# Four gated feed-forward blocks on one core: the order of x pairs and weight halves in the load queue, two group sums three tiles later, a one-element gelu first

## The chip, the cores and the metric

The kernel runs on one core of one Trainium2 chip. The metric is the device time of one execution in microseconds (us); lower is better. All times below are in microseconds unless marked ns.

## What is computed

The input x has the shape (2, 8, 512, 256) in float32. Four layers follow each other. Each normalises x over groups, sends it through a two-matrix feed-forward net of its own for each of eight experts, and adds the result to x:

```python
def _gn(v, G=4, eps=1e-05):
    B_, C_, H_, W_ = v.shape
    g = v.reshape(B_, G, C_ // G, H_, W_)
    m = jnp.mean(g, axis=(2, 3, 4), keepdims=True)
    s = jnp.var(g, axis=(2, 3, 4), keepdims=True)
    return ((g - m) / jnp.sqrt(s + eps)).reshape(v.shape)

x = x + _L0_conv_ref(_gn(x), w1, b1, w2, b2)   # gelu (tanh form), with biases
x = x + _L1_conv_ref(_gn(x), wi, wo)           # gelu (exact), no biases
x = x + _L2_conv_ref(_gn(x), wi, wo)           # gelu (exact), no biases
x = x + _L3_conv_ref(_gn(x), w1, b1, w2, b2)   # gelu (tanh form), with biases
```

Each `ref` is `einsum(gelu(einsum(x, w1) + b1), w2) + b2` for each expert, with w1 of 256 x 1024 and w2 of 1024 x 256. One group of the normalisation is two slabs of 512 x 256, which form a pair. Its mean and variance have to be there before any of its values can be normalised.

## The kernel before

**Tiling.** There are 32 groups g (4 layers times 8 experts). Each has two slabs j of 512 tokens and eight blocks k of 128 hidden columns, so 16 tiles; n counts tiles over all groups, and i is n modulo 16. For a tile TensorE runs `hidden(n)`, six matmuls into `hid_ps` (L370 to L372), and `second(n)`, six matmuls into `out_ps` (L385 to L387). Full precision comes from three products of high and low parts: every operand is split into a rounded `hi` and a rest `lo`. The loop on TensorE (L427) runs `second(n - 3)` and then `hidden(n)`. ScalarE makes h_hi with gelu (L457) and writes gelu's full value back to `hid_ps` (L458); the vector engine (DVE) subtracts for h_lo (L558).

**Weights.** w1_raw and w2_raw hold one group's weights, in two halves. `load_half(g, h)` on SP's queue issues one DMA for w1 and one for w2, each behind a wait that POOL has made the low part of what stood in that buffer (w1_ready, w2_ready; L179 and L183). ScalarE rounds a loaded half to `hi` (L463); POOL makes `lo` (L261).

**x.** The sixteen slabs of x come as eight pairs, `load_pair`, eight DMAs each (L190), into three staging places: `blocks` for pairs 0 to 3, two slabs of `resid` for pairs 4 to 6, two slabs of `x0` for pair 7. DVE takes statistics of a slab (`x_statistics`, L496 and L498) and turns it to its final place (`turn_x`, L515), which adds to x_taken; a place can be loaded again after that. The pairs are used in the order 0, 4, 1, 5, 2, 6, 3, 7. From group 0 to group 2 DVE does this among the h_lo instructions, at tile indices written out by hand (L614 to L650); the statistics of pair 2 are asked for in group 1 at i = 4, those of pair 3 in group 2 at i = 4.

**Group sums.** For the first layer the sums over partitions are made by TensorE with two small matmuls, in four jobs. Job 2 belongs to pairs 1 and 5 (groups 2 and 3), job 3 to the last four pairs (groups 4 to 7). `spread_means` sums the means, DVE makes deviations (`x_deviations`, L530 to L541), `spread_vars` (L408) sums them, DVE ends with `x_variances` (L550 to L554), which stand in groups 1 and 3 for jobs 2 and 3. POOL then raises to the power -1/2 (L318) and normalises the slabs of the next group, hi and lo (L268 to L275), and goes on with the low part of that group's first weight halves (L261). POOL does all this in one fixed order.

**Queues.** SP's instruction stream issues nearly all DMAs in the order in which they are written; an instruction that waits holds all behind it.

Of the kernel before, what the change touches and what calls it, by code (L numbers as in the profile page):

```python
# [11 lines left out]
P = 128  # L12
# [17 lines left out]
PER = J * K  # L30
# [3 lines left out]
GELUS = [ACT.Gelu_apprx_tanh, ACT.Gelu, ACT.Gelu, ACT.Gelu_apprx_tanh]  # L34
# [20 lines left out]
def output_slab(g, j):  # L55
    layer, e = divmod(g, E)
    return 2 * e + j if layer in (0, LAYERS - 1) else e + E * j


def conv_layers(nc, x, w1s, b1s, w2s, b2s, out):  # L60
# [7 lines left out]
    with ctx:  # L68
        def sb(name, shape, dt=F32):
            return ctx.enter_context(nc.sbuf_tensor(name, shape, dt))  # L70
# [4 lines left out]
        def sem(name):  # L75
            return ctx.enter_context(nc.semaphore(name))
# [28 lines left out]
        g_var = sb("g_var", [P, 2, 4])  # L105
        g_tot = sb("g_tot", [P, 2, 2])
        minus_half = sb("minus_half", [P, 2, 2])


        early = resid[:, 11, :]  # L110
# [12 lines left out]
        exponent_set = sem("exponent_set")  # L123
# [5 lines left out]
        x_taken = sem("x_taken")  # L129
# [44 lines left out]
        @block.sync  # L174
        def _(sp):
            def load_half(g, h):
                layer, e = divmod(g, E)
                if g > 0:
                    sp.wait_ge(w1_ready, 2 * g - 1 + h)  # L179
                sp.dma_start(w1_raw[:, :, h * HALF * P:(h + 1) * HALF * P],  # L180
                             w1_v[layer][e, :, :, h * HALF * P:(h + 1) * HALF * P]).then_inc(w1_loaded[h], 16)
                if g > 0:
                    sp.wait_ge(w2_ready, 2 * g - 1 + h)  # L183
                sp.dma_start(w2_raw[:, h * HALF:(h + 1) * HALF, :],
                             w2_v[layer][e, :, h * HALF:(h + 1) * HALF, :]).then_inc(w2_loaded[h], 16)

            def load_slab(pair, i):
                place = stage_of[pair][0]
                for q in range(Q):
                    sp.dma_start(stages[place][q * B:(q + 1) * B, i, :, :],  # L190
                                 x_v[2 * pair + i, q, :, :, :]).then_inc(x_loaded[place][i], 16)

            def load_pair(pair):
                for i in range(2):
                    load_slab(pair, i)

            def store(g, j):
                n = J * (g - E * (LAYERS - 1)) + j
                sp.wait_ge(y_turned, n + 1)
                for q in range(Q):  # L200
                    sp.dma_start(out_v[output_slab(g, j), q, :, :, :],
                                 blocks[q * B:(q + 1) * B, j, :, :]).then_inc(y_stored[j], 16)

            load_slab(0, 0)
            load_half(0, 0)
            for i, b in enumerate(b1s):
                sp.dma_start(b1_rows[i * E * K:(i + 1) * E * K, :],
                             b.rearrange("e (k p) -> (e k) p", p=P)).then_inc(bias_loaded, 16)
            for i, b in enumerate(b2s):
                sp.dma_start(b2_rows[i * E:(i + 1) * E, :], b).then_inc(bias_loaded, 16)  # L210
            load_pair(4)
            load_half(0, 1)

            load_half(1, 0)
            load_half(1, 1)

            sp.wait_ge(x_taken, 2)
            load_pair(1)
            sp.wait_ge(x_taken, 4)
            load_pair(5)  # L220
            load_half(2, 0)
            load_half(2, 1)
            sp.wait_ge(x_taken, 6)
            load_pair(2)
            sp.wait_ge(x_taken, 8)
            load_pair(6)
            load_half(3, 0)
            load_half(3, 1)
            sp.wait_ge(x_taken, 10)
            load_pair(3)  # L230

            sp.wait_ge(xn_ready, 3)
            load_pair(7)
            for g in range(4, G):
                load_half(g, 0)
                if g - 2 >= E * (LAYERS - 1):
                    for j in range(J):
                        store(g - 2, j)
                load_half(g, 1)
            for g in (LAST - 1, LAST):  # L240
                for j in range(J):
                    store(g, j)
            for j in range(J):
                sp.wait_ge(y_stored[j], 16 * Q * E)
# [113 lines left out]
        def _(pe):  # L358
            def hidden(n):
                g, j, k = TILES[n]  # L360
                if k == 0:
                    pe.wait_ge(xn_ready, J * g + j + 1)
                if k % HALF == 0 and j == 0:
                    pe.wait_ge(w1_ready, 2 * g + k // HALF + 1)
                cols = slice(k * P, (k + 1) * P)
                o = hid_ps[:, n % LAG, :]
                for c in range(C):
                    toks = slice(c * N, (c + 1) * N)
                    hi, lo = xn_hi[:, g % 2, j, toks], xn_lo[:, g % 2, j, toks]
                    nc.tensor.matmul(o, w1_hi[:, c, cols], hi, start=(c == 0), stop=False)  # L370
                    nc.tensor.matmul(o, w1_hi[:, c, cols], lo, start=False, stop=False)  # L371
                    mm = nc.tensor.matmul(o, w1_lo[:, c, cols], hi, start=False, stop=(c == C - 1))  # L372
                mm.then_inc(hid_done, 1)
# [53 lines left out]
            for n in range(G * PER + LAG):  # L427
                if n >= LAG:
                    second(n - LAG)
                if n < G * PER:  # L430
                    hidden(n)
                if n == 3:
                    spread_means(1)
                if n == 5:
                    spread_vars(1)
                if n == PER - 1:
                    spread_means(2)
                if n == PER + 6:
                    spread_vars(2)
                if n == 3 * PER - 1:  # L440
                    spread_means(3)
                if n == 3 * PER + 6:
                    spread_vars(3)


        @block.scalar
        def _(act):
            def gelu(n):
                g, j, k = TILES[n]
                layer, e = divmod(g, E)  # L450
                bias = 0.0
                if layer in BIASED:
                    at = (BIASED[layer] * E + e) * K + k
                    bias = b1_cols[:, at:at + 1]
                o = hid_ps[:, n % LAG, :]
                act.wait_ge(hid_done, n + 1)
                nc.scalar.activation(h_hi[:, n % LAG, :], o, GELUS[layer], bias=bias)  # L457
                nc.scalar.activation(o, o, GELUS[layer], bias=bias).then_inc(gelu_done, 1)  # L458

            def round_half(g, h, half_of, loaded, rounded):  # L460
                raw, hi, _ = half_of(h)
                act.wait_ge(loaded[h], 16 * (g + 1))
                nc.scalar.activation(hi, raw, ACT.Copy).then_inc(rounded, 1)  # L463

            for q in range(Q):
                act.dma_start(blocks[q * B:(q + 1) * B, 1, :, :], x_v[1, q, :, :, :]).then_inc(x_loaded[0][1], 16)
            round_half(0, 0, w1_half, w1_loaded, w1_rounded)
            round_half(0, 0, w2_half, w2_loaded, w2_rounded)
            act.wait_ge(bias_ready, 1)
            for n in range(G * PER):  # L470
                g, i = divmod(n, PER)
                gelu(n)
                if g == 0 and i == 0:
                    round_half(0, 1, w1_half, w1_loaded, w1_rounded)
                if g == 0 and i == 2:
                    round_half(0, 1, w2_half, w2_loaded, w2_rounded)

                if g > 0 and i == 1:
                    round_half(g, 1, w1_half, w1_loaded, w1_rounded)
                if g > 0 and i == 2:  # L480
                    act.wait_ge(out_done, C * J * g)
                    round_half(g, 1, w2_half, w2_loaded, w2_rounded)
                if g < LAST and i == (12 if g == 0 else 9):
                    act.wait_ge(hid_done, PLACE[g, 1, HALF - 1] + 1)
                    round_half(g + 1, 0, w1_half, w1_loaded, w1_rounded)
                if g < LAST and i == (14 if g == 0 else 11):
                    act.wait_ge(w2_used, g + 1)
                    round_half(g + 1, 0, w2_half, w2_loaded, w2_rounded)
# [3 lines left out]
        def _(dve):  # L492
# [121 lines left out]
            for n in range(G * PER):  # L614
                g, i = divmod(n, PER)
# [30 lines left out]
                        turn_x(m + i - 10)  # L646
                if g in (1, 3) and i == 4:
                    x_deviations(2 + g // 2)
                if g in (1, 3) and i == 9:
                    x_variances(2 + g // 2)  # L650
                if g > 0:
                    if g - 1 > 0 and i == 0:
# [43 lines left out]
```

## Time and profile before

| | us |
|---|---|
| median of 3 runs | 1432.31 (1432.14 to 1433.97) |
| the profiled execution | 1434.23 |
| its span, first to last instruction | 1432.4 |
| TensorE busy | 1413.1 (99%) |
| ScalarE busy | 730.5 (51%) |
| POOL busy | 629.4 (44%) |
| DVE busy | 588.1 (41%) |

The span is what lies between the first and the last instruction in the profile; the execution's own time has 1.8 us around it. A matmul's recorded duration is longer than the distance to the next one's start, since they are pipelined; distances between starts are used below. The profile marks a line of the kernel with L, a queue's issue with a q behind the engine (SPq), and gives in square brackets how long an engine was idle before an instruction and what ended that.

### The profile page before, as it was taken

To read this page: it belongs to the slowest core of one execution; us is meant where nothing else is said; L and a number is where in the kernel's file an instruction comes from. 1 tells how busy PE (TensorE), PEld (TensorE's weight loads), DVE (VectorE), ACT (ScalarE), POOL (GpSimd) and SP (SyncE) were. 2 spreads that over 40 slices of the span, in tenths; PEclk is the share of its full clock that TensorE was granted. 3 is DMA by queue.
4 is the path that set the end of the run, shared out by engine and by line. 5 is a ranking of instruction groups with operands and counts; after the bars stand their busy time and mean duration, and the time that the engine had idled before them with its cause. 6 is when DMAs were issued, how large, how long until landed. Compare 5 with 4: busy or idle time off the path is not lost.

```text
span 1432.4 us, 15954 instructions
## 1 busy us (share of the span) xinstructions
PE 1413.1 (99%) x6229; PEld 1170.2 (82%) x6229; DVE 588.1 (41%) x945; ACT 730.5 (51%) x1156; POOL 629.4 (44%) x401
## 2 busy tenths in 40 slices
PE   7999999999999999999999999999999999999998
PEld 6877888888888888888888888888888888888886
DVE  6756632444433444323444334444334443333443
ACT  3544555555544544545445545445446555555553
POOL 3526254525635354344542545425453473354420
PEclk9999999999999999999999999999999999999999
DMA  7445111111101111111211111111010331332311
GB/s 176 91 89 118 59 31 58 51 38 59 59 30 44 46 59 59 46 44 30 71 48 59 30 51 55 42 59 59 30 59 30 89 87 38 82 88 64 84 30 30
DMA packets 119052, 85.01 MB, mean 59 GB/s; under 512 B 69680, under 2 KB 102592, under 8 KB 118976
## 3 DMA queue, kind: packets, MB, share of 16 engines
q1 hardware_dynamic: 116864, 83.46, 21.3%
q10 hardware_dynamic: 2112, 0.52, 0.3%
q8 instruction: 49, 0.80, 0.2%
q14 instruction: 27, 0.22, 0.1%
HBM read 75.58 MB, written 8.39 MB: 59 GB/s over the span
## 4 chain that ended last, share of the span: by engine, by line
PE 94%; DMA 1%; DVE 1%; ACT 1%; POOLq 1%; POOL 1%; issue 1%; SPq 0%; DVEq 0%; ACTq 0%
PE out_ps L385 16%; PE hid_ps L370 16%; PE out_ps L386 16%; PE out_ps L387 16%; PE hid_ps L372 16%; PE hid_ps L371 16%; DMA blocks<-x 1%; POOL w_lo L261 1%; POOLq L267 0%; SPq L190 0%; ACT w_hi L463 0%; DVE resid L601 0%; ACT hid_ps L458 0%; DVE bn L496 0%; ACT h_hi L457 0%
## 5 line engine op out<-in xcount | busy, mean ns | idle before, releaser
L558 DVE TENSOR_TENSOR h_lo<-hid_ps,h_hi 128x512 fp32r<-128x512 f32 x512 | 353.6, 691 | 803.7 <-ACT hid_ps L458 803.4
L261 POOL TENSOR_TENSOR w_lo<-w_raw,w_hi 128x1024 fp32r<-128x1024 f32 x128 | 309.5, 2423 | 501.4 <-ACT w_hi L463 501.4
L385 PE MATMUL out_ps<-h_hi,w_hi 128*128 128x512 f32 x1024 | 400.0, 391 | 1.3 <-DVE h_lo L558 1.3
L370 PE MATMUL hid_ps<-xn_hi,w_hi 128*128 128x512 f32 x1024 | 399.1, 390 | 1.7 <-DVE xn_lo L605 1.1
L386 PE MATMUL out_ps<-h_lo,w_hi 128*128 128x512 f32 x1024 | 398.9, 390 | 0.0
L372 PE MATMUL hid_ps<-xn_hi,w_lo 128*128 128x512 f32 x1024 | 398.9, 390 | 0.0
L371 PE MATMUL hid_ps<-xn_lo,w_hi 128*128 128x512 f32 x1024 | 398.8, 389 | 0.0
L387 PE MATMUL out_ps<-h_hi,w_lo 128*128 128x512 f32 x1024 | 398.8, 389 | 0.0
L457 ACT ACTIVATE h_hi<-hid_ps,b_cols 128x512 fp32r<-128x512 f32 x256 | 176.7, 690 | 320.6 <-PE hid_ps L372 320.6
L457 ACT ACTIVATE h_hi<-hid_ps 128x512 fp32r<-128x512 f32 x256 | 153.2, 599 | 351.8 <-PE hid_ps L372 351.8
L370 PEld LDWEIGHTS hid_ps<-xn_hi,w_hi 128*128 128x128 f32 x1024 | 192.5, 188 | 42.4 <-DVE xn_lo L605 1.4
L385 PEld LDWEIGHTS out_ps<-h_hi,w_hi 128*128 128x128 f32 x1024 | 192.7, 188 | 42.1 <-DVE h_lo L558 1.3
L387 PEld LDWEIGHTS out_ps<-h_hi,w_lo 128*128 128x128 f32 x1024 | 192.6, 188 | 40.1
L372 PEld LDWEIGHTS hid_ps<-xn_hi,w_lo 128*128 128x128 f32 x1024 | 192.5, 188 | 40.0
L371 PEld LDWEIGHTS hid_ps<-xn_lo,w_hi 128*128 128x128 f32 x1024 | 192.5, 188 | 39.9
L386 PEld LDWEIGHTS out_ps<-h_lo,w_hi 128*128 128x128 f32 x1024 | 192.7, 188 | 39.6
L458 ACT ACTIVATE hid_ps<-hid_ps,b_cols 128x512 f32<-128x512 f32 x256 | 167.3, 654 | 0.0
L275 POOL TENSOR_TENSOR xn_lo<-x_cur,xn_hi 128x1024 fp32r<-128x1024 f32 x63 | 151.5, 2405 | 9.6 <-issue 0.4
L458 ACT ACTIVATE hid_ps<-hid_ps 128x512 f32<-128x512 f32 x256 | 151.9, 593 | 0.0
L463 ACT ACTIVATE w_hi<-w_raw 128x1024 fp32r<-128x1024 f32 x128 | 140.1, 1095 | 6.6 <-DMA w_raw<-w 6.6
L268 POOL TENSOR_SCALAR x_cur<-resid,neg_mean,rstd 128x1024 f32<-128x1024 f32 x56 | 68.1, 1216 | 12.0 <-issue 11.4
L496 DVE BATCH_NORM_STATS2 bn<-resid 128x6 f32<-128x512 f32 x108 | 69.5, 686 | 4.9
(60 smaller groups left out, 313.3 us busy)
## 6 DMA issues: line engine op xcount, KB each, us to landing
w_raw<-w SPq DMA_DIRECT2D x128, 512.0 KB, 4.0
out<-blocks SPq DMA_DIRECT2D x64, 128.0 KB, 2.5
blocks<-x SPq DMA_DIRECT2D x28, 128.0 KB, 4.5
resid<-x SPq DMA_DIRECT2D x24, 128.0 KB, 4.0
x<-x SPq DMA_DIRECT2D x8, 128.0 KB, 4.1
blocks<-x ACTq DMA_DIRECT2D x4, 128.0 KB, 5.1
resid<-b SPq DMA_DIRECT2D x2, 32.0 KB
resid<-b SPq DMA_DIRECT2D x2, 8.0 KB
```

The source lines that it names most:

```text
L261: nc.gpsimd.tensor_tensor(lo, raw, hi.bitcast(F32), ALU.subtract).then_inc(ready, 1)
L275: nc.gpsimd.tensor_tensor(xn_lo[:, g % 2, j, :], x_cur[:, :], xn_hi[:, g % 2, j, :].bitcast(F32), ALU.subtract).then_inc(xn_ready, 1)
L370: nc.tensor.matmul(o, w1_hi[:, c, cols], hi, start=(c == 0), stop=False)
L371: nc.tensor.matmul(o, w1_hi[:, c, cols], lo, start=False, stop=False)
L372: mm = nc.tensor.matmul(o, w1_lo[:, c, cols], hi, start=False, stop=(c == C - 1))
L385: nc.tensor.matmul(o, w2_hi[:, k, c, :], hi, start=(k == 0), stop=False)
L386: nc.tensor.matmul(o, w2_hi[:, k, c, :], lo, start=False, stop=False)
L387: mm = nc.tensor.matmul(o, w2_lo[:, k, c, :], hi, start=False, stop=(k == K - 1))
L457: nc.scalar.activation(h_hi[:, n % LAG, :], o, GELUS[layer], bias=bias)
L458: nc.scalar.activation(o, o, GELUS[layer], bias=bias).then_inc(gelu_done, 1)
L463: nc.scalar.activation(hi, raw, ACT.Copy).then_inc(rounded, 1)
L558: nc.vector.tensor_tensor(h_lo[:, n % LAG, :], hid_ps[:, n % LAG, :], h_hi[:, n % LAG, :].bitcast(F32), ALU.subtract).then_inc(h_ready, 1)
```

## The change

Three edits. In SP's stream, the x pairs 1, 2, 3, 6 and 7 change places with the weight halves of groups 1 to 3: pair 1 goes ahead of half (1,1), pair 5 ahead of both halves of group 2 with pair 2 behind it, pair 6 between these halves, pair 7 and pair 3 (in that order now) ahead of both halves of group 3. The waits of the pairs stay what they were. The sums of jobs 2 and 3 (`spread_vars`) run three tiles later on TensorE, and the variance steps that read them one tile later on DVE, at i = 10 in place of 9. And ScalarE runs a gelu on one element of each partition ahead of its first rounding, behind a wait for a constant that POOL writes at the start.

```diff
+        act_first = sb("act_first", [P, 1])
...
             load_half(1, 0)
-            load_half(1, 1)
-
             sp.wait_ge(x_taken, 2)
             load_pair(1)
+            load_half(1, 1)
             sp.wait_ge(x_taken, 4)
             load_pair(5)
-            load_half(2, 0)
-            load_half(2, 1)
             sp.wait_ge(x_taken, 6)
             load_pair(2)
+            load_half(2, 0)
             sp.wait_ge(x_taken, 8)
             load_pair(6)
+            load_half(2, 1)
+
+            sp.wait_ge(xn_ready, 3)
+            load_pair(7)
+            sp.wait_ge(x_taken, 10)
+            load_pair(3)
             load_half(3, 0)
             load_half(3, 1)
-            sp.wait_ge(x_taken, 10)
-            load_pair(3)
-
-            sp.wait_ge(xn_ready, 3)
-            load_pair(7)
...
-                if n == PER + 6:
+                if n == PER + 9:
                     spread_vars(2)
...
-                if n == 3 * PER + 6:
+                if n == 3 * PER + 9:
                     spread_vars(3)
...
+            act.wait_ge(exponent_set, 1)
+            nc.scalar.activation(act_first[:, :], minus_half[:, 0, 0:1], GELUS[0])
             round_half(0, 0, w1_half, w1_loaded, w1_rounded)
...
-                if g in (1, 3) and i == 9:
+                if g in (1, 3) and i == 10:
                     x_variances(2 + g // 2)
```

## Rows read from the trace of the kernel before

**Rows 1.** Stretches: length, busy time of five engines, granted clock, DMA share, GB/s.

```profile
21.70:43.10 21.40, 20.12 (x88) 16.07 (x88) 16.15 (x34) 12.92 (x19) 10.69 (x6) 1.00 0.64 132
...
82.90:86.50 3.60, 0.22 (x2) 0.01 (x1) 2.31 (x10) 1.24 (x2) 0.00 (x0) 0.92 1.36 213
86.50:92.60 6.10, 6.10 (x15) 4.88 (x16) 3.80 (x7) 0.16 (x1) 0.00 (x0) 0.50 0.79 126
...
142.60:1425.00 1282.40, 1282.40 (x5661) 1062.30 (x5660) 493.79 (x774) 665.02 (x1060) 564.05 (x357) 1.00 0.18 53
```

**Rows 2.** Timeline of TensorE: start, duration, engine, line, operation, shapes, idle before.

```profile
80.23 0.39 PE L385 MATMUL out_ps<-h_hi,w_hi 128*128 128x512 f32 x1
...
86.49 0.59 PE L408 MATMUL small_ps<-x_dev,spread 128*128 128x4 f32 x2 [3.38 <-DVE x_dev L541]
...
114.26 0.39 PE L385 MATMUL out_ps<-h_hi,w_hi 128*128 128x512 f32 x1
...
130.58 0.39 PE L385 MATMUL out_ps<-h_hi,w_hi 128*128 128x512 f32 x1
...
133.30 0.39 PE L385 MATMUL out_ps<-h_hi,w_hi 128*128 128x512 f32 x1
...
142.55 0.39 PE L385 MATMUL out_ps<-h_hi,w_hi 128*128 128x512 f32 x1
```

**Rows 3.** Timeline of DVE: the statistics that waited for a DMA.

```profile
83.82 1.29 DVE L496 BATCH_NORM_STATS2 bn<-blocks 128x6 f32<-128x512 f32 x2 [4.15 <-DMA blocks<-x]
...
134.58 1.29 DVE L496 BATCH_NORM_STATS2 bn<-blocks 128x6 f32<-128x512 f32 x2 [4.55 <-DMA blocks<-x]
```

**Rows 4.** Timeline of SP's queue: DMA issues.

```profile
19.06 0.38 SPq L184 DMA_DIRECT2D w_raw<-w  x1
...
32.83 0.37 SPq L184 DMA_DIRECT2D w_raw<-w  x1
...
77.10 0.38 SPq L184 DMA_DIRECT2D w_raw<-w  x1
77.53 5.22 SPq L190 DMA_DIRECT2D blocks<-x  x8
...
127.90 5.55 SPq L190 DMA_DIRECT2D blocks<-x  x8
```

**Rows 5.** The page's DMA issues: count, KB each, median us to landing.

```profile
blocks<-x SPq DMA_DIRECT2D x28, 128.0 KB, 4.5
```

**Rows 6.** The chain that ended last: start, us, what (L457's load is a table load).

```profile
23.44 1.28 ACT L457
```

**Rows 7.** Timeline of TensorE in group 0: the two waits.

```profile
26.85 0.47 PE L385 MATMUL out_ps<-h_hi,w_hi 128*128 128x512 f32 x1 [0.75 <-DVE h_lo L558]
...
43.14 0.50 PE L370 MATMUL hid_ps<-xn_hi,w_hi 128*128 128x512 f32 x1 [0.57 <-POOL xn_lo L275]
```

**Rows 8.** Timeline of DVE: the turning that frees `blocks` from pair 1.

```profile
49.30 1.29 DVE L515 STREAM_TRANSPOSE x<-blocks 128x512 f32<-128x512 f32 x2
```

**Rows 9.** Timeline of ScalarE: a rounding behind the first gelu.

```profile
25.89 1.05 ACT L463 ACTIVATE w_hi<-w_raw 128x1024 fp32r<-128x1024 f32 x1
```

**Rows 10.** Timelines of DVE, POOL and TensorE ahead of group 2.

```profile
101.27 0.17 DVE L554 TENSOR_SCALAR x_var<-x_var 128x2 f32<-128x2 f32 x1
102.13 0.69 DVE L558 TENSOR_TENSOR h_lo<-hid_ps,h_hi 128x512 fp32r<-128x512 f32 x1 [0.69 <-ACT hid_ps L458]
...
104.27 0.21 DVE L498 BATCH_NORM_AGGREGATE x_mv<-bn 128x2 f32<-128x12 f32 x1
...
112.53 4.80 POOL L261 TENSOR_TENSOR w_lo<-w_raw,w_hi 128x1024 fp32r<-128x1024 f32 x2
...
115.62 0.39 PE L370 MATMUL hid_ps<-xn_hi,w_hi 128*128 128x512 f32 x1
```

**Rows 11.** Timelines of POOL and TensorE ahead of group 4.

```profile
200.63 4.80 POOL L261 TENSOR_TENSOR w_lo<-w_raw,w_hi 128x1024 fp32r<-128x1024 f32 x2
...
204.23 0.39 PE L370 MATMUL hid_ps<-xn_hi,w_hi 128*128 128x512 f32 x1
```

## The prediction

> **What bounds the kernel now.** I began with the table of stretches. From 142.6 us to the end of the matmuls TensorE is busy for all of 1282.4 us, at clock 1.00 [rows 1]. Nothing that the change touches can shorten that part: there the kernel is as long as its matmuls. What is lost lies before, and the same table shows the worst of it: 3.6 us with almost no matmul from 82.9, then 6.1 us with the granted clock at 0.50, which is the lower of the two levels, 1.2 GHz [rows 1].
>
> Next the matmul engine's own timeline. One tile takes 2.72 us when nothing waits; the groups that start at 130.58 and 133.30 stand that far apart [rows 2]. The group that starts at 80.23 and the one ten tiles later at 114.26 are 34.03 us apart, where ten tiles need 27.20: **6.83 us are lost there** [rows 2]. The wait itself is 3.38 us, named as a wait for the vector engine (x_dev, L541); most of the rest is the slow clock behind it [rows 1, 2]. In the same way the three tiles from 133.30 to 142.55 take 9.25 instead of 8.16, **1.09 us lost** [rows 2].
>
> Who was late? The vector engine stood idle for 4.15 us before the statistics at 83.82 and for 4.55 before those at 134.58, both times for a DMA into `blocks` [rows 3]. The sync engine's timeline says why: the pair that is read at 83.82 was issued at 77.53, straight behind a weight half issued at 77.10 that had waited for POOL to release its buffer; the pair at 127.90 stood in the same way [rows 4]. An x piece lands some 4.5 us after its issue [rows 5]. So the transfers are not slow, they are issued late, held by weight halves that nobody needed yet.
>
> Two smaller waits lie at the start. The chain that ended last runs through ScalarE's table load at 23.44 (1.28 us) [rows 6] and comes back to TensorE at 43.14. TensorE waited 0.75 us before 26.85 and 0.57 before 43.14, for what hangs on that load [rows 7].
>
> **Part 1, the order of the load queue.** Nothing is added: the same 128 KB x pieces and 512 KB halves are issued, in another order. Pair 1 (L218) now needs only the first pair's turning, done long before; it goes out behind the half issued at 19.06 [rows 4]. Pair 2 (L224) is moved past both halves of group 2 and waits for x_taken 6, which comes from the turning that began at 49.30 [rows 8]. It is issued from about 51 and lands before 62; its statistics are asked for at 79.67 (83.82 less the 4.15 of idle) [rows 3], some 18 us later. Pair 6 goes ahead of half (2,1), pair 7 behind it at about 77. Pair 3 waits for x_taken 10, the turning four tiles behind the statistics at 79.67: 79.7 + 4 x 2.72 = 90.6. Its eight pieces take about 5.5 us to issue, as at 77.53 and 127.90 [rows 4], and land near 101; its statistics come sixteen tiles behind those of pair 2, 43.5 us after 79.7, so some 20 us later. What queues behind the new waits are weight halves. Half (1,1) comes behind pair 1, which is out by about 25, and its second part was held by POOL until 32.83 anyway [rows 4]. Half (2,1)'s second part was held until 77.10, and pair 6 ahead of it goes out near 66 to 71, behind tile 14's turning. Half (3,0) stands behind pair 3, out near 97, and waits for POOL's low part of group 2, after 110 (below). So the halves lose nothing, covered by waits for POOL that they have anyway; were that cover gone, each pair ahead would cost them its 5 to 6 us of issue [rows 4]. Both DVE waits go. That removes 6.83 us less about 0.2 for the two small matmuls of the group sum, which stay: **-6.6 us**. The second wait goes whole: **-1.1 us**.
>
> **Part 2, the early gelu.** ScalarE loads gelu's table while it waits for the first weights instead of at 23.44. A Copy right behind a gelu runs at 25.89 with no load of its own [rows 9], so I expect one load in place of two. The one-element instruction waits for a POOL fill of the first 2 us and hides in idle time ahead of the first weights. The gain is bounded by 0.75 (the wait at 26.85, all that TensorE can win there but its restart) and 1.30 (the load and its gap, if all that hangs on it moves) [rows 6, 7]. The gate at 43.14 comes from POOL, whose input moves by the full load but then meets sums that TensorE makes. I take the middle: **-1.0 us**.
>
> **Part 3, the sums three tiles later.** Here the change has a price. The second group sum runs on TensorE three tiles later (n = 25), and the vector engine's variance steps move from i = 9 to i = 10. With pair 2 early there would hardly be a wait at the old place, so this edit brings little; but POOL's work for group 2 hangs on these steps. POOL runs the power, two normalisations and then the low part of the group's first weight half, strictly in that order. Before, the last variance step ended at 101.44, ahead of tile 26's h_lo at 102.13. In the new place the steps come behind that h_lo, and behind the x statistics of i = 10 too, whose aggregate ended at 104.48. The three short steps add about 0.55 (an estimate: three times the last one's 0.17, and their gaps), so they would end at 105.03 in the old trace [rows 10]. The shift is 105.03 - 101.44 = 3.6 us. The slack: the low part of the first half ended at 114.93 (112.53 and half of 4.80) and the first matmul of group 2 began at 115.62, so 0.69 [rows 10]. That matmul reads what POOL makes, and no other tile may pass it. **TensorE waits 3.6 - 0.7 = 2.9 us, with a restart 3.0: +3.0 us.** The stall that goes stands ahead of all of this, of the h_lo as of the matmul; without it both come sooner by the same time, and the difference stays. The bounds are 0 (if POOL caught up) and 3.7 (no slack).
>
> The same for the third sum: the variance steps move by one tile, 2.72, with no statistics in their way. POOL's low part for group 4 ended at 203.03, the matmul began at 204.23, slack 1.20 [rows 11]. 2.72 - 1.20 = 1.5, with a restart **+1.6 us**, bounds 0 and 2.8.
>
> **The sum:** -6.6 - 1.1 - 1.0 + 3.0 + 1.6 = -4.1 us. The profiled execution took 1434.2 with a span of 1432.4; the timed runs' median is 1432.3, 1.9 below the profiled one and next to its span. So the profiled time would be 1430.1, and the median **1428.2**.
>
> **Rivals.** (a) *The clock falls in the new wait.* The gap of 0.75 lies in a stretch at clock 1.00 throughout; the one of 3.38 lost the clock [rows 1, 2, 7]. The 3.0 us ahead of group 2 lie nearer the latter. The 6.1 us at half clock were all busy and so lost 3.0; the clock was down some 0.6 us before them too (0.92 as the mean over 3.6 us), so 3.4 where all of it falls on matmuls [rows 1]. I take 3.1, near the measured stretch: 1428.2 + 3.1 = **1431.3**. The Trainium skill (TensorE: Matmul & The Clock Gate, Loop structure matters more than you think) holds that a long wait between groups of matmuls sends the engine cold; by that rule this rival's time comes out, and the trace agrees with it for the gap of 3.38 us, while this trace has none of 3.0. The wait of 1.6 could lose the clock too, giving 1434.4. For the forecast speaks only that the gap is shorter than the one seen. (b) *POOL catches up and no new wait appears:* 1428.2 - 4.6 = **1423.6**. Against it: POOL's chain is fixed work in a fixed order, with 0.69 and 1.20 of slack. (c) *The change doesn't do what it says:* pair 2 is still late, because the queue is held by something else than the halves. It decides if that pair lands after 79.7. Then only the table load is won and the moved sums still cost: 1432.3 - 1.0 + 4.6 = **1435.9**, slower. Against it stand the 18 us of room. (d) *A second table load stays* where the first gelu runs: 1428.2 + 1.0 = **1429.2**.
>
> **How the numbers follow.** The measurement can tell 0.2% from no change, 2.9 us: under 1429.4 is faster, above 1435.2 slower. Chances: forecast 0.50, clock lost in the wait of 3.0 us 0.27, in both 0.04, (b) 0.08, (c) 0.04, (d) 0.07. The range goes down to the case in which only the wait ahead of group 4 is real, 1428.2 - 3.0 = 1425.2, and up to the clock lost at its dearest with the table load at its least, 1428.2 + 3.4 + 0.3 = 1431.9, rounded to 1432. It leaves out (b), (c) and the clock lost twice, 0.16. Faster: the forecast but for its upper edge 0.48, (b) 0.08, most of (d) 0.05: 0.61. Same: 0.27 + 0.04 + 0.04 = 0.35. Slower: 0.04.
>
> **What would show it.** Right: pair 2 issued near 50 us; no DVE idle for DMA ahead of the statistics; no wait of TensorE at the second sum; only one table load before the first matmul of a tile; a TensorE wait of about 3 us ahead of group 2, released by POOL's w_lo (L261), and one of about 1.5 us ahead of group 4, each at the first hid_ps matmul of its group. Wrong: no such waits (then POOL's slack was read wrongly), the clock at 0.50 behind the first of them, or a weight half that ACT waits for.

## The result, and the profile after

| | before | after |
|---|---|---|
| median | 1433.49 us (22 runs, 1430.06 to 1435.01) | 1430.34 us (22 runs, 1429.34 to 1432.23) |
| profiled execution | 1434.23 | 1430.09 |
| its span | 1432.4 | 1428.3 |
| first matmul of tile 8 to the end of the span | 1389.3 | 1386.4 |

The ratio of the runs is 0.998, with a 95% interval of 0.9975 to 0.9986: between 2.0 and 3.6 us faster. The medians are 3.15 us apart, the profiled executions 4.1. That is 0.2%, about the least that the prediction said can be told from no change. The last line of the table is worked out (1432.4 - 43.14 and 1428.3 - 41.92) and will be used below: what lies ahead of tile 8 differs between profiles of one kernel, what lies behind it agreed in the two pairs of profiles that there are (table below). All figures are from undisturbed runs; two executions of the kernel before that took 5608 and 8186 us, in the session of e4, e5, e6 and e8, are left out.

SP's queue after the change, from the timeline of its DMA issues (start, duration of the issues, line, count); it answers to [rows 4]:

```profile
19.52 6.61 SPq L191 DMA_DIRECT2D blocks<-x  x8
...
31.57 0.38 SPq L185 DMA_DIRECT2D w_raw<-w  x1
...
46.85 4.03 SPq L191 DMA_DIRECT2D blocks<-x  x8
...
75.89 0.38 SPq L185 DMA_DIRECT2D w_raw<-w  x1
...
90.58 4.03 SPq L191 DMA_DIRECT2D blocks<-x  x8
```

Pair 1 goes out at 19.52, ahead of half (1,1), pair 2 at 46.85 in place of 77.53, pair 3 at 90.58 in place of 127.90. The weight halves at 31.57 and 75.89 are issued about 1.2 us sooner than their counterparts at 32.83 and 77.10: these two, behind pairs 1 and 6, did not become late, and ScalarE waits for no weight half behind the start. The statistics that waited 4.15 us for pair 2 [rows 3] start without a wait, in DVE's timeline:

```profile
78.55 1.29 DVE L500 BATCH_NORM_STATS2 bn<-blocks 128x6 f32<-128x512 f32 x2
...
96.47 0.21 DVE L502 BATCH_NORM_AGGREGATE x_mv<-bn 128x2 f32<-128x12 f32 x1
...
97.02 0.17 DVE L558 TENSOR_SCALAR x_var<-x_var 128x2 f32<-128x2 f32 x1
```

The last line is the last variance step in its new place, behind the aggregate of i = 10 in the line above it. The wait for pair 3 is gone too. What DVE's statistics wait for in the whole execution, before and after (total us, times, longest; what is left after the change is one wait at the start):

```profile
DVE bn L496 <- DMA blocks<-x: 19.9, 6, 8.7
...
DVE bn L500 <- DMA blocks<-x: 8.6, 1, 8.6
```

Two of TensorE's waits in the same form, and the two places of the first of them in its timeline with POOL's work next to them:

```profile
PE hid_ps L371 <- POOL w_lo L262: 4.2, 2, 2.7
...
PE hid_ps L371 <- POOL xn_lo L276: 0.2, 1, 0.2
```

```profile
107.59 0.39 PE L388 MATMUL out_ps<-h_hi,w_lo 128*128 128x512 f32 x1
110.70 0.47 PE L371 MATMUL hid_ps<-xn_hi,w_hi 128*128 128x512 f32 x1 [2.72 <-POOL w_lo L262]
...
198.09 0.39 PE L388 MATMUL out_ps<-h_hi,w_lo 128*128 128x512 f32 x1
199.95 0.47 PE L371 MATMUL hid_ps<-xn_hi,w_hi 128*128 128x512 f32 x1 [1.47 <-POOL w_lo L262]
```

```profile
108.21 4.73 POOL L262 TENSOR_TENSOR w_lo<-w_raw,w_hi 128x1024 fp32r<-128x1024 f32 x2
...
197.44 4.75 POOL L262 TENSOR_TENSOR w_lo<-w_raw,w_hi 128x1024 fp32r<-128x1024 f32 x2
```

Both waits are new: before, the first matmuls of groups 2 and 4 found the low part ready [rows 10, 11]. Now the first of POOL's two low parts ends about 110.6 and 199.8, and the matmul follows at once. The distances between starts are 3.11 and 1.86 where 0.23 is usual, so **2.88 and 1.63 us are lost**. In the stretch around the first, the granted clock of this execution stays at 1.00 (columns as in [rows 1]):

```profile
105.00:112.00 7.00, 4.28 (x20) 3.24 (x19) 1.38 (x2) 1.42 (x3) 6.85 (x4) 1.00 0.03 4
```

ScalarE has one table load in place of two, with the one-element gelu behind it and the first rounding waiting for its weights as before:

```profile
2.83 1.28 ACT L470 ACT_TABLE_LOAD   x1 [2.83 <-issue]
4.12 0.20 ACT L470 ACTIVATE act_first<-minus_half 128x1 f32<-128x1 f32 x1
10.17 1.06 ACT L464 ACTIVATE w_hi<-w_raw 128x1024 fp32r<-128x1024 f32 x1 [5.84 <-DMA w_raw<-w]
...
23.49 0.69 ACT L458 ACTIVATE h_hi<-hid_ps,b_cols 128x512 fp32r<-128x512 f32 x1 [10.43 <-PE hid_ps L373]
```

h_hi starts at 23.49, where the table load stood before (23.44, [rows 6]). The first matmul of tile 8 comes at 41.92 instead of 43.14 [rows 7], 1.2 us sooner.

### The profile page after: what moved, and what is told of

It is laid out like the page before. It is cut to its first block, busy times and chain, and to the rows that moved or that the text cites. A ratio compares the mean times of both kernels' runs of the same rounds, so it can differ in the third digit from the quotient of the medians.

```text
span 1428.3 us, 15954 instructions
## 1 busy us (share of the span) xinstructions
PE 1409.4 (99%) x6229; PEld 1167.7 (82%) x6229; DVE 587.9 (41%) x945; ACT 729.4 (51%) x1156; POOL 629.3 (44%) x401
## 4 chain that ended last, share of the span: by engine, by line
PE 93%; issue 2%; POOLq 1%; POOL 1%; DVE 1%; ACT 1%; DMA 0%; DVEq 0%; SPq 0%; ACTq 0%
PE hid_ps L371 16%; PE hid_ps L373 16%; PE hid_ps L372 16%; PE out_ps L386 16%; PE out_ps L388 16%; PE out_ps L387 16%; POOL w_lo L262 1%; POOLq L268 0%; DMA blocks<-x 0%; POOL xn_lo L276 0%; POOLq L273 0%; POOLq L275 0%; ACT w_hi L464 0%; DVE resid L605 0%; ACT hid_ps L459 0%
```

## The experiments

The theory for these runs: three separate terms, the load order -7.7 us, the table load -1.0, the late sums +4.6, and the last comes from DVE's place alone. The main rivals: the late place pays for itself, or the parts do not add.

| kernel | span | tile 8 starts | from there to the end | median of runs | ratio to before, 95% |
|---|---|---|---|---|---|
| before | 1432.4 | 43.14 | 1389.3 | 1433.49 | |
| after | 1428.3 | 41.92 | 1386.4 | 1430.34 | 0.998 (0.9975 to 0.9986) |
| e1, sums and variances back | 1423.8 | 42.16 | 1381.6 | 1425.45 | 0.9948 (0.9934 to 0.9961) |
| e7, order only | 1425.3 | 43.62 | 1381.7 | 1427.25 | 0.9958 (0.9944 to 0.9971) |
| e2, sums only | 1436.2 | 42.99 | 1393.2 | 1437.23 | 1.0026 (1.0015 to 1.0037) |
| e3, gelu only | 1430.6 | 41.62 | 1389.0 | 1432.52 | 0.9994 (0.9985 to 1.0003) |
| e4, variances back | 1424.3 | 42.65 | 1381.6 | 1426.52 | 0.9948 (0.9931 to 0.9965) |
| e5, TensorE's sums back | 1429.9 | 43.47 | 1386.4 | 1431.18 | 0.9982 (0.9972 to 0.9992) |
| e8, pair 2 only | 1425.4 | 43.09 | 1382.3 | 1427.85 | 0.9955 (0.9941 to 0.997) |
| e6, variances at i = 11 | 1438.9 | 42.90 | 1396.0 | 1439.20 | 1.004 (1.0026 to 1.0054) |
| e9, variances first | 1427.7 | 42.75 | 1384.9 | 1429.48 | 0.9965 (0.9952 to 0.9979) |
| e10, after again | 1429.4 | 43.00 | 1386.4 | 1430.88 | 0.9978 (0.9969 to 0.9987) |
| e11, as e1 again | 1422.7 | 41.09 | 1381.6 | 1424.95 | 0.9938 (0.9925 to 0.995) |

Each ratio is to runs of the kernel before in the same session; a median stands for 4 to 10 runs, 22 in the first two lines. Tile 8's start is read from TensorE's timeline of each kernel, and the fourth column is the span less this start. Its worth shows in the pairs of equal kernels: after and e10 have 1386.4 both, e1 and e11 1381.6 both, though the spans in each pair differ by 1.1 us.

**e1: undo the late sums.**

```diff
-                if n == PER + 9:
+                if n == PER + 6:
...
-                if n == 3 * PER + 9:
+                if n == 3 * PER + 6:
...
-                if g in (1, 3) and i == 10:
+                if g in (1, 3) and i == 9:
```

> The changed kernel with both sums and variance steps back at their old places (n = PER + 6 and i = 9); queue order and early gelu stay. Theory: the late variance steps cost 3.0 + 1.6 us, TensorE's waits for POOL's w_lo ahead of groups 2 and 4 vanish, the span is about 1423.7 (1428.3 - 4.6). Rival: the late place pays for itself, since in the old place TensorE waits at the second sum for DVE's deviations even with pair 2 early; then that wait shows at small_ps (L409), 2 to 4 us, and the span stays at 1427 to 1429.

The span is 1423.8, 4.5 below the changed kernel's, and no wait for w_lo is left. POOL's low part and the matmul ahead of group 2, from the timelines of POOL and TensorE:

```profile
104.94 4.81 POOL L262 TENSOR_TENSOR w_lo<-w_raw,w_hi 128x1024 fp32r<-128x1024 f32 x2
```

```profile
108.06 0.39 PE L371 MATMUL hid_ps<-xn_hi,w_hi 128*128 128x512 f32 x1
```

The first part ends at 107.3, 0.7 ahead of the matmul: the slack of before, 0.69, is there again. At the second sum in its old place TensorE does not wait either; its small matmuls start at 81.98, where the tile's last matmul lets them. The rival falls.

**e7: the load order alone.** The kernel before with the SP part of the change's diff and nothing else; its first lines:

```diff
             load_half(1, 0)
-            load_half(1, 1)
-
             sp.wait_ge(x_taken, 2)
             load_pair(1)
+            load_half(1, 1)
...
```

> The kernel before with the new load order alone. Theory: 6.6 + 1.1 us go, span about 1424.7 (1432.4 - 7.7), no DVE wait for a DMA in groups 1 and 2. Rival: the order needs the later sum to pay; then TensorE waits about 3 us at the second sum and the span is near 1428.

Span 1425.3, 0.6 above the theory's number. The part behind tile 8 is 7.6 shorter than before, where the theory had 7.7; the rest is a slow start of this execution (below, at e10). Of the rival's wait there is nothing. The median of the runs fell by less, 5.8 us against the kernel before in its session.

**e2: the late sums alone**, in the kernel before.

```diff
-                if n == PER + 6:
+                if n == PER + 9:
...
-                if n == 3 * PER + 6:
+                if n == 3 * PER + 9:
...
-                if g in (1, 3) and i == 9:
+                if g in (1, 3) and i == 10:
```

> The kernel before with the later sums and variance steps alone. Theory: DVE still waits some 4.2 us for pair 2, but TensorE no longer stands at the second sum; it waits 1 to 2 us for h_lo instead and keeps its clock, which saves about 5.0; the variance steps then cost 2.9 + 1.6 as in the full change. Span about 1432 (1432.4 - 5.0 + 4.6). Rival, that the parts simply add: 1432.4 + 4.6 = 1437.0.

Span 1436.2: this expectation missed by 4 us and the rival's number is nearer, but not for its reason. TensorE's timeline, POOL next to it, DVE's wait, and one stretch:

```profile
88.62 0.52 PE L385 MATMUL out_ps<-h_hi,w_hi 128*128 128x512 f32 x1 [2.93 <-DVE h_lo L558]
...
116.65 0.77 PE L370 MATMUL hid_ps<-xn_hi,w_hi 128*128 128x512 f32 x1 [2.76 <-POOL w_lo L261]
117.22 0.63 PE L371 MATMUL hid_ps<-xn_lo,w_hi 128*128 128x512 f32 x1
```

```profile
85.35 1.29 DVE L496 BATCH_NORM_STATS2 bn<-blocks 128x6 f32<-128x512 f32 x2 [5.82 <-DMA blocks<-x]
```

```profile
88.00:92.00 4.00, 3.38 (x9) 2.69 (x10) 3.83 (x8) 0.00 (x0) 0.00 (x0) 0.62 0.87 154
...
116.00:120.00 4.00, 3.35 (x9) 2.69 (x10) 0.00 (x0) 0.41 (x1) 2.88 (x2) 0.57 0.40 128
```

The wait did move from the second sum to h_lo, as expected, but pair 2 landed later here (its issue took 6.55 us where it took 5.22 before, and DVE was idle for 5.82 us instead of 4.15), so it was 2.93 us and not 1 to 2. And **both waits lost the granted clock**: 0.62 and 0.57 in the stretches behind them. The second is the same wait for w_lo as in the changed kernel, 2.76 us against 2.72, and the changed kernel kept its clock there in its profile. So rival (a) of the prediction can happen: with a wait of this length the clock was lost in one profile and kept in another. The seven executions of e2 also lie far apart, from 1432.0 to 1437.2 of span: the shortest, with the highest mean clock (0.997), is where the theory put it. Whether it kept its clock in both waits is not shown, as it has no profile.

**e3: the early gelu alone**, in the kernel before.

```diff
+            act.wait_ge(exponent_set, 1)
+            nc.scalar.activation(act_first[:, :], minus_half[:, 0, 0:1], GELUS[0])
             round_half(0, 0, w1_half, w1_loaded, w1_rounded)
```

> The kernel before with the one-element gelu alone. Theory: 1.0 us less, span 1431.4, one table load ahead of the first matmul and none at the first h_hi. Rival: the wait for pair 2 near 83 us takes it up, span 1432.4 (that wait then longer by 1.0).

Tile 8 starts at 41.62, 1.5 sooner than before (0.3 of which the first matmul of the kernel was sooner), and the part behind is the same within 0.3; TensorE's wait at the second sum is 3.31 us, 3.38 before, so the rival's longer wait did not come. The ratio's interval reaches over 1: the trace shows the gain, the runs alone don't.

**e4 and e5: which half of the late sums costs.** Both start from the changed kernel. e4:

```diff
-                if g in (1, 3) and i == 10:
+                if g in (1, 3) and i == 9:
```

e5:

```diff
-                if n == PER + 9:
+                if n == PER + 6:
...
-                if n == 3 * PER + 9:
+                if n == 3 * PER + 6:
```

> The changed kernel with the variance steps alone back at i = 9; TensorE's sums stay three tiles late. Theory: the price is all in DVE's place, not in TensorE's; DVE finds the sum ready, both waits for POOL's w_lo vanish, span 1423.8 as with both edits undone. Rival: DVE now waits for the late sum (L550's copy idle by over 1 us) and POOL starts later than with both undone, span 1425 to 1428.

> The changed kernel with TensorE's sums alone back three tiles; the variance steps stay at i = 10. Theory: nothing changes, waits of about 2.7 and 1.5 us for POOL's w_lo stay, span 1428.3. Rival: the late sum on TensorE is what costs, span about 1424.

Behind tile 8, e4 has the 1381.6 of e1, and e5 the 1386.4 of the changed kernel, with waits of 2.7 and 1.5 us for w_lo again. TensorE's place of the sums costs and brings nothing; the whole 4.8 us is DVE's place. The two waits themselves make 4.5 of it (2.88 + 1.63); where the other 0.3 lies was not traced. e5's span is 1.6 above the expected 1428.3, all of it ahead of tile 8 (43.47).

**e8: pair 2 alone ahead of group 2's halves**, in the kernel before.

```diff
-            load_half(2, 0)
-            load_half(2, 1)
             sp.wait_ge(x_taken, 6)
             load_pair(2)
+            load_half(2, 0)
+            load_half(2, 1)
```

> The kernel before with pair 2 alone ahead of both halves of group 2. Theory: this one place carries 6.6 us, span 1425.8 (1432.4 - 6.6), the DVE wait of 4.15 us is gone, the one for pair 3 (4.5 us of DVE, 0.6 us of TensorE) stays. Rival: the next pair or a half becomes late, so that less than 5 us go.

7.0 us go behind tile 8, with one moved pair. DVE still waits for pair 3, in its timeline:

```profile
127.47 1.29 DVE L496 BATCH_NORM_STATS2 bn<-blocks 128x6 f32<-128x512 f32 x2 [4.08 <-DMA blocks<-x]
```

but TensorE loses only 0.6 there in place of 1.09 (the three tiles from 126.67 to 135.47 take 8.80 where 8.16 would do), which is what e7 has over e8. So pair 2 is the cause of nearly all: of the 7.0, about 0.45 come from the smaller wait for pair 3.

**e6: the variances one more tile late** than in the changed kernel.

```diff
-                if g in (1, 3) and i == 10:
+                if g in (1, 3) and i == 11:
```

> The changed kernel with the variance steps one more tile late, at i = 11. Theory: both waits for POOL's w_lo grow by 2.7 us, to about 5.4 and 4.2, and both now lose the granted clock in every execution, for 3 to 7 us each at half speed, so 1.5 to 3.4 us more: span 1437 to 1440. Rival, that waits for POOL cost no clock: 1428.3 + 5.4 = 1433.7.

The waits in TensorE's timeline and the stretches around the first:

```profile
114.34 0.77 PE L371 MATMUL hid_ps<-xn_hi,w_hi 128*128 128x512 f32 x1 [5.38 <-POOL w_lo L262]
...
208.97 0.76 PE L371 MATMUL hid_ps<-xn_hi,w_hi 128*128 128x512 f32 x1 [4.10 <-POOL w_lo L262]
```

```profile
112.00:116.00 4.00, 1.66 (x4) 1.40 (x5) 0.00 (x0) 0.00 (x0) 4.00 (x2) 0.67 0.12 29
116.00:122.00 6.00, 6.00 (x19) 4.70 (x19) 2.04 (x3) 1.77 (x3) 0.57 (x1) 0.65 0.52 159
```

5.38 and 4.10, the expected 5.4 and 4.2, and both lose the clock (0.50 from 209 to 212 us behind the second). The part behind tile 8 grows by 9.6, of which 5.3 are the longer waits; the other 4.3 are put down to the two stretches at half clock. All six executions lie between 1436.7 and 1438.9 of span with a mean clock of 0.992, which fits a loss in each of them; one has a profile.

**e9: the variances at i = 10, but ahead of the x statistics** of that tile.

```diff
+                if g in (1, 3) and i == 10:
+                    x_variances(2 + g // 2)
                 if g in (1, 2):
                     m = 4 * (g + 1)
...
-                if g in (1, 3) and i == 10:
-                    x_variances(2 + g // 2)
```

> The changed kernel with the variance steps still at i = 10 but ahead of the x statistics of that tile. Theory: the statistics in their way are 1.65 us of the 3.6 us of shift; the wait ahead of group 2 falls from 2.7 to about 1.1 us, the one ahead of group 4 stays at 1.5, span 1426.6. Rival: only the tile counts, the wait stays near 2.7 and the span at 1428.3.

```profile
110.00 0.47 PE L371 MATMUL hid_ps<-xn_hi,w_hi 128*128 128x512 f32 x1 [1.15 <-POOL w_lo L262]
```

The wait ahead of group 2 is 1.15 us, the one ahead of group 4 stays (1.43), and the part behind tile 8 is 1.5 shorter than the changed kernel's. The term of the sum is made of a tile and of the statistics, as worked out. The span is 1.1 above the theory's 1426.6; this profile too has a slow start.

**e10 and e11: the changed kernel and e1 again, on one chip.**

> The changed kernel again, on one chip with the kernel that has the sums at their old places. Theory: the wait ahead of group 2 is within a few tenths of one that loses the granted clock, so some executions come 1 to 3 us above the 1428.3 us of span; the median span is near 1428.5 and the median 4 to 5 us above the other kernel's. Rival: the waits never lose the clock, and the executions lie as close together as the other kernel's, within 2 us.

> The changed kernel with sums and variance steps at their old places, again. Theory: median time about 1425.5, 4.5 to 5 us below the changed kernel on the same chip and about 0.5% below the kernel before. Rival: the earlier median came from few runs, and the two differ by less than 3 us.

The medians are 5.9 us apart, more than the expected 4 to 5 and than the 4.8 that the traces show behind tile 8; the kernel with the sums at their old places is the fastest of all, 0.6% below the kernel before. The wait ahead of group 2 kept its clock again in e10's profiled execution. But that one is 1.1 us longer than the first profile of the same kernel, and all of it lies ahead of tile 8. The first matmuls of tile 0 and of tile 8 and one stretch of the start in e10:

```profile
21.35 0.50 PE L371 MATMUL hid_ps<-xn_hi,w_hi 128*128 128x512 f32 x1 [2.21 <-DVE xn_lo L609]
...
43.00 0.50 PE L371 MATMUL hid_ps<-xn_hi,w_hi 128*128 128x512 f32 x1 [0.22 <-POOL xn_lo L276]
```

```profile
22.00:24.00 2.00, 2.00 (x6) 1.55 (x5) 1.83 (x5) 0.00 (x0) 0.00 (x0) 0.50 1.31 235
```

and the first matmul of tile 0 and that stretch in the first profile of the changed kernel, which started tile 8 at 41.92:

```profile
21.73 0.50 PE L371 MATMUL hid_ps<-xn_hi,w_hi 128*128 128x512 f32 x1 [1.17 <-DVE xn_lo L609]
```

```profile
22.00:24.00 2.00, 2.00 (x10) 1.62 (x10) 1.76 (x4) 0.51 (x1) 0.00 (x0) 1.00 1.29 242
```

In e10 the very first tiles ran at half clock, in the other profile not: from the first matmul to tile 8 it takes 21.65 us against 20.19. e4, e5, e6, e7 and e9 show the same slow start. This, and not the wait ahead of group 2, made the difference between these two profiles.

What comes just ahead tells the two kinds of start apart. The kernel runs 22 warm-up matmuls (L426 in the changed kernel) and then waits for DVE's xn_lo. In the seven profiles with a fast start they take 4.63 to 5.06 us, the wait behind them is 1.12 to 1.56 us, and the clock stays at 1.00. In the six with a slow start the clock was back at 1.00 earlier in the warm-up, which took only 4.04 to 4.37 us; the wait behind it is 1.83 to 2.40 us, and the clock falls to 0.50 again for the first tiles. No run tested this by itself, and why the clock rises sooner in some executions is open.

For this profile, then, the expectation named the wrong place. The other nine executions of e10 have no profile. The ten lie 2.5 us apart from lowest to highest, those of e11 0.8, so the rival's spread (within 2 us) is not met either. Whether the wait ever loses its clock in the changed kernel stays open: its profiles do not show it, but of the 22 executions in the table of results five have a mean clock of 0.995, and they took 1431.0 to 1432.23 us, about 1.6 more than the median of the others.

## Why the prediction was right or wrong

**The bound and its cause** held: pair 2 came late because weight halves stood ahead of it, and e8 shows that moving it alone brings 7.0 us.

**Part 1**, -7.7: e7 shows -7.6 behind tile 8. The split was a little off: once pair 2 is early the wait for pair 3 costs 0.6 and not 1.09, and pair 2 alone brings 7.0 and not 6.6, so the two waits were not independent. Pair 2 was issued at 46.85, not from about 51: the prediction took the turning at 49.30 from the old trace, but pair 1 comes earlier too, and its turning then begins at 45.54. With 18 us of room this changed nothing. The cover of the halves held; the two that answer to rows of before are issued sooner than there.

**Part 2**, -1.0: tile 8 starts 1.2 sooner, inside the bounds. That one load is left was right. What the prediction did not see is that this gain depends on the clock at the start. From the first matmul to tile 8 it takes 20.19 us where it took 21.44, so 1.25 are won; with a slow start it takes 21.65 (e10) against 22.12 with the old table load (e7), so only 0.5.

**Part 3**, +3.0 and +1.6: measured 2.88 and 1.63 between starts, and 4.8 in all behind tile 8 (e1 against after). The slack of 0.69 came back within a tenth in e1, e9 confirms the share of the statistics, e4 and e5 that it is DVE's place. The reading that settled this was the distance between POOL's last low part and the first matmul of the group, which no idle time shows.

**The sum** was -4.1 for the profiled execution, 1430.1; measured were 1430.09. That it fits so closely is luck: the terms are off by 0.1 to 0.2 each and partly cancel, and both profiled executions happened to have a fast start.

The **median** was put at 1428.2 and is 1430.34. The step that failed is the one from the profile to the median: "the timed runs' median is 1432.3, 1.9 below the profiled one", carried over to the changed kernel. Over 22 runs the median of the kernel before is only 0.7 below its profiled execution, and that of the changed kernel is 0.25 above its own. So the base of three runs was 1.2 too low, and the gain between the profiles, 4.1, is 0.9 more than that between the medians, 3.15. Together that is the miss of 2.1. What makes one execution longer than another was not settled; the kind of start alone made 1.1 us between two profiles, but which share of the executions starts slowly was not measured.

**Rival (a)**, the clock: not in the profiles of the changed kernel, but e2 lost it at a wait of 2.76 us for the same operation. The measured median lies nearer to this rival's 1431.3 than to the forecast; what speaks for the forecast is the profile, in which the clock stays at 1.00 behind the wait, and for single executions without a profile the rival is not excluded. **Rivals (b), (c) and (d)** did not come about. The Trainium skill (TensorE: Matmul & The Clock Gate, Loop structure matters more than you think) holds that a long DMA wait between matmuls sends the engine cold. With that the runs agree for waits of 5.38 and 4.10 us (e6) and 2.93 and 2.76 (e2), here for POOL and DVE; those of 2.72 to 2.74 kept the clock.

## What to carry to other kernels

In a queue that issues in order, put the transfer whose destination is free early ahead of those that wait for a buffer, and check only that what now stands behind it still waits for its own buffer longer. Before a step is moved later to spare one engine a wait, follow the whole chain behind it to where it meets the bound engine, and read its slack as the distance between the producer's end and the consumer's start: 0.69 us of slack took 3.6 us of delay badly, and the move saved nothing. Compare two profiled executions from the first point at which they agree, since the start can differ by a microsecond in one and the same kernel, and do not carry the distance between one profiled execution and a median of three runs over to another kernel.

## What the runs showed of the hardware that was not expected

A wait of 2.76 us (3.14 between starts) lost the granted clock in e2, while waits of 2.72 to 2.74 (3.11 to 3.13) kept it in after, e5 and e10. The length alone does not decide: at the start, waits of 1.83 to 2.40 us behind the warm-up matmuls lost it in six profiles, and those of 1.12 to 1.56 kept it in seven. What else decides was not found out. So one and the same kernel can have its first tiles at either clock: 1.00 from 22 to 24 us in one profile, 0.50 in the other, which costs 1.5 us from the first matmul to tile 8.
